# Adding the experts' output bias on the tokens by block-diagonal products, instead of in every expert piece

### Which function is being tuned?

```python
xn = _layernorm(x)                                   # x: (16, 256, 128)
s = attn(xn, w_q, w_k, w_v, w_out, scale)            # 16 heads of 8, one shared k and v
t = rmsnorm(xn) * norm_scale                         # 4096 tokens x 128
logits = t @ gate_w + gate_b                         # 8 experts
top_v, top_i = top_k(logits, 2); probs = softmax(top_v)
w = zeros((T, 8)).at[arange(T)[:, None], top_i].set(probs)
acc = sum over e of w[:, e] * (swiglu(t @ w1[e] + b1[e]) @ w2[e] + b2[e])
out = x + s * silu(xn + acc)
```

### What does the change do?

The bias product leaves the pieces. VectorE computes each token's share of each expert (four more small steps in unit 8 of the attention, `w == 12`), two transposes turn these shares, ScalarE copies them out, and at `w` 18 to 25 one f32 product a unit (32 rows, 512 columns, eight in all) multiplies the turned shares of four tiles by a block-diagonal copy of the biases. VectorE adds each result on the tokens, after their rows for the experts were made. The bf16 split of the biases and its way through DRAM are gone; the biases come as a 256 KB array. Reading back the experts' results starts one unit later (`EXPERTS_AT + 2`), and the tanh steps are spread by `i // 2` from `EXPERTS_AT + 3`.

```diff
-KEYS_AT, LATE_KEYS_AT, ROUTE_AT, RANK_AT, BIAS_AT = 2, (12, 13), 5, 7, 13
-W1_AT, B1_AT = (15, 16, 17, 18, 19, 20, 21, 22), 16
+KEYS_AT, LATE_KEYS_AT, ROUTE_AT, RANK_AT, SHARE_AT = 2, (12, 13), 5, 7, 17
+W1_AT, B1_AT, B2_AT = (15, 16, 17, 18, 19, 20, 21, 22), 16, (18, 19, 20, 21, 22, 23, 24, 25)
...
-    return EXPERTS_AT + 2 + (9 * i) // 16
+    return EXPERTS_AT + 3 + i // 2
...
+    if w == SHARE_AT:
+        items += [("shares", 0)]
+    if w in B2_AT:
+        items += [("b2", B2_AT.index(w))]
...
-                if u == EXPERTS_AT + 1:
+                if u == EXPERTS_AT + 2:
                     for r in range(Y_SLOTS):
                         sp.wait_ge(y_out[r], 16 * sum(len(pieces(q)) for q in range(r, BLOCKS, Y_SLOTS)))
                 for i in range(B):
-                    if EXPERTS_AT + max(1, i // 2) == u:
+                    if EXPERTS_AT + max(2, i // 2) == u:
                         load_y(i)
...
+            pool.wait_ge(m["b2_ok"], len(B2_AT))
             for i in range(B):
                 add_first(i)
...
+            def turn_shares():
+
+                bank = ring(("shares", 0))
+                pe.wait_ge(m["share_ok"], 1)
+                for h in range(2):
+                    last = te.transpose(ps[:, bank, h * P:(h + 1) * P], share_at[:, h * P:(h + 1) * P], ident[:, :])
+                last.then_inc(m["shT_ps"], 1)
+
+            def bias_of(k):
+
+                bank = ring(("b2", k))
+                at = slice(32 * (k % 4), 32 * (k % 4) + 32)
+                pe.wait_ge(m["shT_sb"], 1)
+                pe.wait_ge(m["w_in"], 16 * N_W)
+                te.matmul(ps[:, bank, :], shares_T[at, k // 4, :], b2_rows[at, :], start=True, stop=True).then_inc(m["b2_ps"], 1)
...
-                        te.matmul(yt, ones_b[:, :], bias_rows[:, bass.ds(e * D, D)], start=True, stop=False)
                         for c in range(2):
                             last = te.matmul(yt, hid[:, v % HID, c, t * P:(t + 1) * P],
-                                             w2_sb[:, bass.ds(e * 2 * D + c * D, D)], start=False, stop=(c == 1))
+                                             w2_sb[:, bass.ds(e * 2 * D + c * D, D)], start=(c == 0), stop=(c == 1))
...
+            def add_bias(k):
+
+                dve.wait_ge(m["b2_ps"], k + 1)
+                dve.wait_ge(m["row_ok"], TOPK * 4 * (k + 1))
+                x4 = xn_all[:, 4 * k:4 * k + 4, :].rearrange("p t d -> p (t d)")
+                ve.tensor_tensor(x4, x4, ps[:, ring_bank(("b2", k)), :], ALU.add).then_inc(m["b2_ok"], 1)
```

More of the change, by code:

```diff
@@ L155, in build @@
         q_dram = nc.dram_tensor("q_dram", [B, 3, P, S], BF16, kind="Internal").ap()
-        bias_dram = nc.dram_tensor("bias_dram", [3, E * D], BF16, kind="Internal").ap()
         sorted_dram = nc.dram_tensor("sorted_dram", [EB * P, ROW], F32, kind="Internal").ap()
@@ L167, in build @@
         e_col = sb("e_col", [P, 1])
[L168 to L171, removed]
+        b2_rows = sb("b2_rows", [P, 4 * D])
         wq_sb = sb("wq_sb", [P, D])
@@ L198, in build @@
         b1_hot = key_mem[0:E, 1024:1024 + PIECES]
+        kvg_flat = kvg[:, :, :].rearrange("p t c -> p (t c)")
+        shares_T = kvg_flat[:, 240:496].rearrange("p (h c) -> p h c", h=2)
+        share_at = kvg_flat[:, 496:752]
         k_stack = sb("k_stack", [P, TOKENS], BF16)
@@ L257, in build @@
             qz_in qa_in stat var_ok std_ok rstd_ok ms_ok rms_ok r_ok xn_ok xp_ok xT_ps xT_sb q_ps q_sb kv_ps kv_sb krow_ok kst_ps kst_sb v_ok
-            bias_ok b1_in hot_ok b1_ps b1_sb bias_w bias_r rows_ok dve qd_ok qp_ok q_w0 q_w1
+            b1_in hot_ok b1_ps b1_sb share_ok shT_ps shT_sb b2_ps b2_ok dve qd_ok qp_ok q_w0 q_w1
             qs_in0 qs_in1 qs_in2 qs_in3 qs_in4 qs_in5 qs_in6 qs_in7 nb_ok yb_in3 yb_in4 yb_in5 yb_in6 yb_in7 yb_in8
@@ L303, in released @@
             return {"exp": (m["exp_ok"], n + 1), "mT": (m["mT_sb"], n + 1), "onT": (m["onT_sb"], n + 1),
-                    "s": (m["s_ok"], n + 1), "keys": (m["kst_sb"], n + 1), "rank": (m["rank_sb"], 1), "b1": (m["b1_sb"], 2),
+                    "s": (m["s_ok"], n + 1), "keys": (m["kst_sb"], n + 1), "rank": (m["rank_sb"], 1), "b1": (m["b1_sb"], 2), "shares": (m["shT_sb"], 1),
+                    "b2": (m["b2_ok"], n + 1),
                     "xT": (m["xT_sb"], n + 1), "q": (m["q_sb"], n + 1), "kv": (m["kv_sb"], n + 1)}[kind]
@@ L333, in _ @@
             for dst, src in (
-                (bias_in[:, :], b2.rearrange("(p c) -> p c", p=P)),
+                (b2_rows[:, :], b2),
                 (gb_row[:, :], gate_b.rearrange("(a d) -> a d", a=1).to_broadcast([P, E])),
@@ L455, in attend @@
                     fill_pads(w - 2)
[L456 to L461, removed]
                 if w == 14:
@@ L464, in attend @@
                     sp.wait_ge(m["route_ok"], 1)
+                    sp.wait_ge(m["share_ok"], 1)
                     sp.dma_start(w2_sb[:, :], w2).then_inc(m["w2_in"], 16)
@@ L526, in constants @@
                         base=TOPK * TOKENS, channel_multiplier=PAD_TILES).then_inc(m["pad_ok"], 1)
-                gp.memset(bias_rows[:, :].bitcast(F32), 0.0).then_inc(m["rows_ok"], 1)
             def split_q(i):
@@ L749, in evac_b1, with evac_shares @@
                 sc.activation(b1_st[:, :, 2:4], halves_of[:, :, 2:4], ACT.Identity, bias=ones_f[:, 0:1]).then_inc(m["b1_sb"], 1)
+            def evac_shares():
+                bank = ring_bank(("shares", 0))
+                act.wait_ge(m["shT_ps"], 1)
+                sc.activation(shares_T[:, :, :], ps[:, bank, 0:2 * P].rearrange("p (h c) -> p h c", h=2), ACT.Copy
+                              ).then_inc(m["shT_sb"], 1)
             def evac_mT(b):
@@ L822, in attend @@
                     evac_b1()
+                if w == SHARE_AT:
+                    evac_shares()
                 exps(u, 4, 6)
@@ L1103, in attend @@
                     bias_columns()
+                if w == SHARE_AT:
+                    turn_shares()
+                if w in B2_AT:
+                    bias_of(B2_AT.index(w))
                 scores_exp(u, 4)
@@ L1135, in expert @@
                         pe.wait_ge(*released(i))
-                    pe.wait_ge(m["bias_r"], 16)
-                    pe.wait_ge(m["rows_ok"], 1)
                     pe.wait_ge(m["w2_in"], 16)
@@ L1284, in late_inverses @@
                 ve.reciprocal(rms, lnb[:, 5, :]).then_inc(m["r_ok"], 1)
[L1286 to L1292, removed]
             def mark(ins):
@@ L1371, in shares @@
                 ve.tensor_tensor(rows[:, :, 1, D + 1], rs[:, 7, :], rs[:, 5, :], ALU.mult).then_inc(m["p_ok"], 1)
+                mark(ve.tensor_tensor(rs[:, 6, :], rs[:, 7, :], rs[:, 5, :], ALU.mult))
+                yield
+                mark(ve.tensor_tensor(t3(2), t3(4), over_e(rs[:, 7, :]), ALU.mult))
+                yield
+                mark(ve.tensor_tensor(share_at.rearrange("p (t e) -> p t e", e=E), t3(5), over_e(rs[:, 6, :]), ALU.mult))
+                yield
+                ve.tensor_tensor(share_at, share_at, rt[2], ALU.add).then_inc(m["share_ok"], 1)
             def one_hot():
@@ L1483, in attend @@
                         late_inverses()
-                    if w == BIAS_AT and r == 0:
-                        biases()
                     if r == 2 and u % 2 == 0 and u >= 2:
@@ L1497, in attend @@
                         route(1, 3)
+                    if w == LATE_KEYS_AT[0] and r < 3:
+                        route(1, 1)
+                    if w in B2_AT and r == 2:
+                        add_bias(B2_AT.index(w))
                     if w == RANK_AT and r == 3:
@@ L1565 @@
     a["w2"] = np.ascontiguousarray(w2.transpose(2, 0, 1, 3).reshape(P, E * 2 * D))
-    a["b2"] = np.ascontiguousarray(L0_ffn_mlp2_b).reshape(-1)
+    a["b2"] = np.zeros((4, 4, E, 4, D), np.float32)
+    for t in range(4):
+        a["b2"][:, t, :, t, :] = np.asarray(L0_ffn_mlp2_b)
+    a["b2"] = a["b2"].reshape(P, 4 * D)
     a["scale"] = np.ascontiguousarray(L0_attn_softmax_scale)
```

### What does the profiler show before the change?

The page is one execution under the profiler, slowest core; times in us unless marked ns, Lnnn a source line. Parts: engine busy times, 40 slices in busy tenths (PEclk is TensorE's granted clock), DMA queues, the critical chain, the costliest instruction groups (busy, mean ns, idle before and its releaser), DMA issues.

```text
span 406.6 us, 8664 instructions
## 1 busy us (share of the span) xinstructions
PE 367.0 (90%) x2636; PEld 238.7 (59%) x2636; DVE 301.9 (74%) x616; ACT 285.5 (70%) x674; POOL 268.2 (66%) x404
## 2 busy tenths in 40 slices
PE   1889699897989999999998999999999989998983
PEld 0667474333444444444437999999999944443321
DVE  5768989969988886878775667766776767888432
ACT  4874387555677776867776777677677687887992
POOL 7263044526888888888800788888878885287980
PEclk9999889879999999999999999999999999999998
DMA  5544065471222255455435888989897217335211
GB/s 164 134 123 114 0 239 172 143 250 60 75 69 95 79 184 134 117 158 124 121 101 171 261 283 263 286 285 285 267 279 249 75 48 202 106 102 159 69 46 46
DMA packets 53843, 62.38 MB, mean 153 GB/s; under 512 B 6571, under 2 KB 39339, under 8 KB 53670
## 3 DMA queue, kind: packets, MB, share of 16 engines
q1 hardware_dynamic: 48902, 52.82, 43.6%
q0 software_dynamic: 4320, 8.92, 6.3%
q10 hardware_dynamic: 576, 0.08, 0.1%
HBM read 42.45 MB, written 18.95 MB: 151 GB/s over the span
## 4 chain that ended last, share of the span: by engine, by line
PE 72%; DVE 15%; ACT 9%; issue 4%; ACTq 0%; DVEq 0%
PE ps L1154 15%; PE ps L998 13%; PE ps L985 11%; PE ps L967 11%; PE ps L1176 9%; DVE neg L1446 8%; ACT probs L797 3%; PE ps L944 2%; PE ps L1163 2%; PE ps L953 2%; PE ps L1054 2%; PE ps L1034 1%; ACT qs L701 1%; PE ps L1043 1%; PE ps L929 1%
## 5 line engine op out<-in xcount | busy, mean ns | idle before, releaser
L1446 DVE TENSOR_REDUCE neg<-ps 128x4 f32<-128x1024 f32 x128 | 155.0, 1215 | 37.8 <-PE ps L985 37.6
L797 ACT ACTIVATE probs<-ps 128x512 f32<-128x512 f32 x256 | 142.0, 599 | 38.6 <-PE ps L967 36.2
L967 PE MATMUL ps<-qs,k_stack 96*128 96x512 bf16 x256 | 90.2, 385 | 5.2 <-ACT probs L797 2.3
L985 PE MATMUL ps<-k_stack,qs 93*128 93x256 bf16 x512 | 81.7, 284 | 7.3 <-DVE neg L1446 7.1
L576 POOL DMA_INDIRECT sorted_dram<-rows,pos_i x64 | 65.1, 1018 | 11.2 <-POOL rows L571 10.2
L998 PE MATMUL ps<-probs,v_all 128*32 128x512 f32 x512 | 69.4, 614 | 2.2 <-ACT probs L797 2.2
L1154 PE MATMUL ps<-early 128*128 128x128 f32 x568 | 69.6, 275 | 1.3 <-ACT early L870 1.3
L601 POOL DMA_INDIRECT y_dram<-early,xs_most x48 | 46.7, 974 | 35.9 <-ACT early L879 23.1
L1154 PEld LDWEIGHTS ps<-early 128*128 128x128 f32 x568 | 66.3, 192 | 2.6 <-issue 2.6
L985 PEld LDWEIGHTS ps<-k_stack,qs 93*128 93x128 bf16 x512 | 50.6, 102 | 28.5 <-DVE neg L1446 7.9
L1528 DVE TENSOR_SCALAR probs<-ps,key_mem 128x128 f32<-128x128 f32 x142 | 40.0, 345 | 35.5 <-PE ps L1154 30.8
(11 more groups left out here) (165 smaller groups left out, 452.9 us busy)
## 6 DMA issues: line engine op xcount, KB each, us to landing
early<-in_w SPq DMA_DIRECT2D x71, 256.0 KB
qs<-q_dram SPq DMA_DIRECT2D x32, 288.0 KB
sorted_dram<-s_b SPq DMA_DIRECT2D x6, 780.0 KB, 4.7
early<-y_dram SPq DMA_DIRECT2D x16, 256.0 KB, 4.0
xs_most<-sorted_dram SPq DMA_DIRECT2D x24, 130.0 KB, 3.7
q_dram<-early SPq DMA_DIRECT2D x16, 192.0 KB, 3.6
rows<-in_x SPq DMA_DIRECT2D x8, 256.0 KB
out<-rows SPq DMA_DIRECT2D x16, 128.0 KB, 2.0
```

The lines of the kernel that those rows point to most:

```text
L797: sc.activation(probs[:, u % 2, k, :], ps[:, bank, :], ACT.Exp).then_inc(m["exp_ok"], 1)
L967: te.matmul(ps[:, bank, :], k_stack[0:KALL, at:at + P], qs[0:KALL, u % QS, j * 512:(j + 1) * 512], start=True, stop=True).then_inc(m["exp_ ...
L985: last = te.matmul(ps[:, 3 + 2 * (n % 2) + i // 2, (i % 2) * S:(i % 2 + 1) * S], qs[0:KTOP, u % QS, at:at + P], k_stack[0:KTOP, b * S:(b + ...
L1446: ve.tensor_reduce(neg[:, b % 2, st, h:h + 4], ps[:, 3 + 2 * (n % 2):5 + 2 * (n % 2), :].rearrange("p a (e t) -> p (a e) t", e=2), AX, ALU ...
```

### What were the times without the change?

| what | value |
|---|---|
| time, median of 3 runs | 405.92 us (404.76 to 409.46) |
| the profiled execution's own time, and its span | 408.29 us, 406.6 us |
| busy in the whole span | PE 367.0, DVE 301.9, ACT 285.5, POOL 268.2 us |
| PE busy, attention ahead of the experts, 150 to 190 us | 39.30 of 40 us |
| PE busy, last units ahead of the experts, 190 to 222 us | 29.50 of 32 us |
| PE busy, experts, 232 to 326 us | 94.00 of 94 us |
| PE busy, after the experts, 335 to 390 us | 51.75 of 55 us |
| bias products (line 1174), first and last start | 222.0 and 328.1 us |
| DVE, one 128x512 f32 result of two tensors (line 1537) | 693 ns |
| PE, one f32 instruction of 512 columns (line 998) | 614 ns from start to end |

### What was expected?

TensorE was taken to bound both changed stages, the experts and the attention ahead of them. The terms -4.1 + 7.4 + 0.4 - 1.0 + 0.5 summed to about +3.2 us, 409.2 us, range 405.3 to 413.0.

### Faster or slower?

The edit cost 3.8% of the run time.

The changed kernel takes 421.98 us (median of 10 runs, 418.9 to 422.68) against 408.47 us of the kernel before on the same chip (10 runs, 403.1 to 413.05): ratio 1.0375, interval 1.033 to 1.0421. It is slower by some 13.5 us, outside the range.

| stage, us | before | after | difference |
|---|---|---|---|
| start to the turn of the values near 155 us (unit 12) | 155.19 | 155.16 | 0.0 |
| from there to the first transpose of expert rows ("ahead") | 57.51 | 68.86 | +11.35 |
| from there to the end of the last w2 product ("experts") | 116.28 | 108.81 | -7.47 |
| from there to the next turn of the values ("handover") | 8.79 | 17.33 | +8.54 |
| from there to the end | 68.79 | 69.78 | +0.99 |

What follows compares the result with a forecast made beforehand.

Steps and rivals of the forecast that it cites:

- TensorE bounds both stages: Experts and the attention ahead of them: TensorE busy all of 94 us and 39.3 of 40 us, so changes there show.
- Seventy-one of them give 4.0 to 4.3 us back: Among the experts: 71 bf16 bias products removed, each 0.06 us of the chain, give TensorE back 4.0 to 4.3 us.
- A product is two of these, about 0.9 us: Attention units: a bias product is two f32 instructions of 512 columns, 0.44 to 0.50 us each; eight cost 7.0 to 7.9 us.
- Using 32 rows made a product no shorter: Added bias products: using only 32 of the rows was said to make a product no shorter.
- The extra product can hide part of: Attention units: TensorE waits for ScalarE once in two units; the added product hides part of that, 1 us off.
- hold a ring bank, which may cost a few tenths a unit: VectorE's eight adds, 0.7 us each, fit its idle time but hold a ring bank, perhaps a few tenths a unit.
- GpSimd scatters the experts' results at its own pace, so the readback doesn't come 4 us sooner: End of the experts: GpSimd waits on itself before 69 of the pieces, so the readback comes no 4 us sooner.
- Nothing in the sum for the handover and TensorE's clock in it: From experts back to attention: the sum had no term for this stretch or for a lower TensorE clock.
- I add 0.5 us at the end: End of the kernel: 0.5 us added, with readback and gates one unit later and the last gate staying in its unit.
- The rival's price: Small-row products overlap neighbours on TensorE, the rest hides in its waits: 403.5 us; no chance of its own given.

### Why was the prediction wrong?

The main cause of the 13.5 us: eight long f32 products, each in a unit that TensorE already filled, cost more than 71 short bf16 products gave back (+11.35 us ahead of the experts, from about 155 us on, against -7.47 us among them, in the profiled executions), and the handover behind the experts, from their last w2 product to the next turn of the attention's values, in which TensorE now ran 13.65 us at half clock, cost another 8.54 us. The first part is shown by both halves on their own: with the bias product taken out of the pieces and nothing put in its place, the experts took 109.03 us (116.28 before) and the stage ahead of them 57.51 us, as before; with the eight products added and a bf16 product left in every piece, the stage ahead took the same 68.86 us as in the changed kernel. These stages are from one profiled execution of each kernel.

- **TensorE bounds both stages: right.** What was taken from it or put on it showed in full: the experts took 108.75 to 109.03 us in every kernel without the products in the pieces and 116.28 to 116.42 us in every one with them.
- **"Seventy-one of them give 4.0 to 4.3 us back": the mechanism right, the size too small.** It was 7.47 us. The chain of waits gave a bias product 0.06 us, but the four w2 instructions behind each one took 0.50 us, and eight in a row, once no bias product stands between them, take 0.89 us, 0.11 instead of 0.125 us each. A block fell from 3.12 to 2.90 us; by the chain, half of that is the product itself and half what it cost its neighbours. Putting a bf16 product of zeros back into every piece brought the experts to 116.39 us again.
- **"A product is two of these, about 0.9 us": close, 1.05 us in the chain.** Without VectorE's adds, the seven products and the turn of the shares made the stage ahead 8.41 us longer; the eighth runs after the experts. Using 32 rows made a product no shorter, as said: each of its two instructions took 0.52 us, and a group of four with 128 rows and as many columns takes 0.50 us (eight of line 998 in 0.99 us in the kernel before). The Trainium skill, in "TensorE: Matmul & The Clock Gate", section "Part 3: Packing small matmuls — row/col tiling", says that a product of few rows leaves most of the array idle and that several can run at once in different rows. No run here put several bias products side by side; the trace shows the price of one alone, 1.05 us.
- **"The extra product can hide part of" TensorE's wait for ScalarE, 1 us off: failed.** That wait for ScalarE is 0.61 us of the chain in every second unit, before and after, so nothing came off.
- **VectorE's adds "hold a ring bank, which may cost a few tenths a unit": right in kind, and left out of the sum.** With the adds taken out the stage ahead was 2.94 us shorter, 0.42 us for each of seven products. TensorE waited 2.4 us in all for them: the product's bank was wanted again three places later, before the add was done.
- **"GpSimd scatters the experts' results at its own pace, so the readback doesn't come 4 us sooner": right, and its other end was missed.** With the bias product taken out and nothing put in, the last scatter started at 336.56 us, against 335.03 before, though the experts were 7.25 us shorter. GpSimd needs 1.56 us a piece (0.97 for the scatter, 0.31 for a fill, 0.28 of waiting). TensorE's new 2.90 us a block is under twice that, so TensorE runs ahead until the six output slots are full: ScalarE waited 2.47 us for a scatter to land, and TensorE stopped for 1.66 us where it had stopped for 0.50. With GpSimd's fill between the scatters cut to a tenth this wait was gone, the handover took 12.46 us instead of 17.33, and the kernel 417.05 us.
- **Nothing in the sum for the handover and TensorE's clock in it: the step that failed.** The handover had no term and cost 8.54 us more. After the experts the granted clock fell to its lower level, 1.2 GHz, for 13.65 us, with TensorE busy all of that time; the eighth product took 2.07 us there and 1.05 us at full clock, so some 6.8 us of the 8.54, an estimate from half of 13.65, are lost to the clock. TensorE had idled 1.29 and 1.66 us in the 4 us ahead of the fall. Moving the eighth product ahead of the experts brought the handover to 12.19 us, the smaller fill to 12.46, both to 10.25, and each of these kernels took about 417 us. So either of the two things that the change put into the handover (the eighth product and the wait for a slot), taken away, gives back nearly 5 us, and together they give no more: moving the product costs 1.2 us ahead of the experts, the clock fell for 3.41 us even with both gone, and the end was 1.5 us longer there.
- **"I add 0.5 us at the end": close in size,** 0.99 us; with the bias product taken out and nothing put in its place it was 1.03 us, and what makes it is not shown.
- **The rival's price, 403.5 us "so that only the 4 us taken off the experts show", is wrong as a sum:** 405.92 less 4 us is 401.9 us. The products didn't hide behind their neighbours either: those that the chain names added 1.05 us each. Even with nothing put in, the kernel took 405.01 us, as the handover and the end took back 3.42 us of the 7.25.

By sizes: -4.1 forecast and -7.5 measured; +6.8 (7.4 + 0.4 - 1.0) forecast for all eight products and +11.35 measured for seven; 0 and +8.5 in the handover, the eighth product's 1.05 us among it; +0.5 and +1.0 at the end. The first two errors nearly cancel (+2.7 forecast, +3.9 measured); most of the miss is the handover.

What stays open is why the clock falls in one kernel and not in another, and for how long. Ahead of that place TensorE idled 1.07 and 0.50 us in the kernel before, where the clock held, and 1.06 and 0.51 us with the eight products added and a bf16 product left in every piece, where it fell and was low for 13.65 us without any wait for a slot. With only the eighth of these products, the same instructions behind the experts, it was low for 3.41 us and fell some 4 us later. Each length is from one profiled execution. The Trainium skill, in the same page, section "Part 1: The HAM clock gate (the "warmup" mystery)", says that the gate watches how busy TensorE has been in a window that runs freely and isn't tied to the kernel's start. That would allow two lengths for the same instructions, but no run here set where such a window starts.

### What carries over to other kernels?

On a full TensorE a product's price went by its type and its columns: 0.06 us for a bf16 product of 128 columns, 1.05 us for an f32 product of 512 columns, though it used only 32 rows. Count both for what goes in as for what comes out, and look at what the instruction costs its neighbours in the chain too (another 0.05 us here). When a stage becomes faster, look for the slower partner behind it and count the buffers between them: here it was the last of 36 blocks that met the wait. And where TensorE passes from one stage to another with stops, price the granted clock too: here a longer stop (1.66 us for 0.50) and a product of 1.05 us made the handover 8.54 us longer, and taking either away gave back some 5 us of it.

### What did the runs show of the hardware that was not expected?

- Removing a bf16 product from between f32 products gave back twice its own 0.06 us: the f32 instructions behind it go from 0.125 to 0.111 us each. Whether it is the other type or the extra instruction that slows them, no run here separates.
- The granted clock stayed at half for 13.5 us while the records show TensorE busy for all 13.50 us (45 instructions); in the kernel with the bias product taken out and nothing put in, behind a stop of 1.40 us, it was back after 3.41 us.
- The kernel before spread more than the changed one: its ten times on one chip went from 403.1 to 413.05 us, the changed kernel's from 418.9 to 422.68 us. Whether the clock in the handover makes that spread isn't shown, as only one execution of it was profiled.
